# Router logits carried as eight extra columns of a residual, in a patch embedding, Mamba and mixture-of-experts kernel

**Profile.** The page is one execution under the profiler, slowest core; times in us unless marked ns, Lnnn a source line. Parts: engine busy times, 40 slices in busy tenths (PEclk is TensorE's granted clock), DMA queues, the critical chain, the costliest instruction groups (busy, mean ns, idle before and its releaser), DMA issues.

```text
span 247.1 us, 3740 instructions
## 1 busy us (share of the span) xinstructions
PE 218.6 (88%) x1339; PEld 149.8 (61%) x1349; DVE 151.3 (61%) x261; ACT 116.8 (47%) x216; POOL 127.4 (52%) x111
## 2 busy tenths in 40 slices
PE   8899999899898889877898899979999999999950
PEld 4775745454554455533564466846568888888830
DVE  0048788967999899989989892475924121212010
ACT  0220367667778796876867752230533322222210
POOL 4013100047899997999998995220000154444552
PEclk9997999999999999999999999985899999999995
DMA  7999500100000000000000000020002468786422
GB/s 237 315 243 335 199 0 0 37 3 1 0 0 0 4 0 0 0 1 3 1 0 0 0 3 0 0 74 0 4 0 65 162 147 226 207 212 185 86 22 23
DMA packets 9116, 17.26 MB, mean 70 GB/s; under 512 B 1880, under 2 KB 5960, under 8 KB 9002
## 3 DMA queue, kind: packets, MB, share of 16 engines
q1 hardware_dynamic: 5770, 14.45, 18.2%
q0 software_dynamic: 1664, 1.08, 4.6%
q10 hardware_dynamic: 1664, 1.50, 2.3%
HBM read 14.99 MB, written 1.81 MB: 68 GB/s over the span
## 4 chain that ended last, share of the span: by engine, by line
PE 66%; DVE 12%; issue 8%; ACT 5%; DMA 4%; POOL 2%; SPq 1%; DVEq 0%; POOLq 0%; ACTq 0%
PE ps L1214 14%; PE ps L1381 8%; PE ps L1177 5%; PE ps L1388 5%; PE ps L1350 4%; PE ps L1395 4%; DMA xT<-xT_dram 3%; DVE xT L884 3%; PE ps L1045 3%; ACT Cs L605 2%; PE ps L1064 2%; DVE ps L875 2%; PE ps L1397 2%; PE ps L1323 2%; PE ps L1183 2%
## 5 line engine op out<-in xcount | busy, mean ns | idle before, releaser
L425 POOL TENSOR_TENSOR hc<-xT,Cs 128x592 f32<-128x592 f32 x24 | 34.5, 1439 | 27.6 <-ACT Cs L605 26.2
L884 DVE TENSOR_TENSOR_SCAN xT<-dA,ps 128x592 f32<-128x592 f32 x36 | 48.5, 1374 | 0.4
L605 ACT ACTIVATE Cs<-ps 128x592 f32<-128x592 f32 x47 | 31.1, 662 | 22.2 <-PE ps L1177 19.2
L425 POOL TENSOR_TENSOR xT<-xT,Cs 128x592 f32<-128x592 f32 x23 | 33.9, 1494 | 4.6 <-issue 3.4
L1214 PE MATMUL ps<-hc,ident 128*128 128x296 f32 x96 | 28.9, 427 | 1.1 <-POOL hc L425 1.0
L875 DVE TENSOR_TENSOR ps<-mix,ps 128x592 f32<-128x592 f32 x36 | 27.0, 769 | 4.4 <-PE ps L1177 3.2
L599 ACT ACTIVATE dA<-mix,negA 128x576 f32<-128x576 f32 x36 | 27.7, 772 | 0.8 <-DVE mix L861 0.8
L1010 DVE TENSOR_TENSOR act<-dA,ps 128x352 f32<-128x352 f32 x16 | 8.3, 521 | 32.2 <-ACT dA L687 31.8
L1214 PE MATMUL ps<-xT,ident 128*128 128x296 f32 x88 | 27.2, 431 | 0.0
L1177 PE MATMUL ps<-cparts,sel 96*128 96x512 bf16 x88 | 18.5, 291 | 6.4 <-ACT Cs L605 6.3
L411 POOL TENSOR_TENSOR rst<-veps,halfpow 128x3 f32<-128x3 f32 (+2 forms) x8 | 7.3, 912 | 28.9 <-DVE veps L755 22.5
(11 more groups left out here) (194 smaller groups left out, 368.3 us busy)
## 6 DMA issues: line engine op xcount, KB each, us to landing
w<-W_dram SPq DMA_DIRECT2D x8, 768.0 KB, 4.4
w<-W_dram SPq DMA_DIRECT2D x8, 384.0 KB, 3.5
xT<-xT_dram SPq DMA_DIRECT2D x6, 320.0 KB, 4.9
sel<-sel_dram SPq DMA_DIRECT2D x1, 1152.0 KB, 15.9
tokW<-tokW_dram ACTq DMA_DIRECT2D x6, 96.0 KB, 5.1
w<-w_dram ACTq DMA_DIRECT2D x1, 438.0 KB, 13.3
out_dram<-h SPq DMA_DIRECT2D x4, 96.0 KB
out_dram<-zrow SPq DMA_DIRECT2D x2, 132.0 KB
```

The lines of the kernel that those rows point to most:

```text
L425: nc.gpsimd.tensor_tensor(hc[j], hs[j], Cs[j][:], ALU.mult).then_inc(s_hc[j], 1)
L605: nc.scalar.activation(Cs[j][:], across(COPIED), ACT.Copy).then_inc(s_Cs[j], 1)
L884: V.tensor_tensor_scan(hs[j], decayed, driven, 0.0, ALU.mult, ALU.add).then_inc(s_scan[j], 1)
```

**Timings so far.**

| what | value |
|---|---|
| median of 3 runs | 247.55 us (245.66 to 249.04) |
| profiled execution | 248.87 us, span of the trace 247.1 us |
| PE busy | 218.6 us, 88% of the span |
| DVE busy | 151.3 us, 61% |
| POOL busy | 127.4 us, 52% |
| ACT busy | 116.8 us, 47% |
| chain that ended last | PE 66%, DVE 12%, issue 8%, ACT 5%, DMA 4%, POOL 2% |

**Computes.**

```python
h = tok_embed(x)                        # patches @ W.T + b, layer norm; class token in front: 592 x 192
def attn(x):                            # bottleneck 96, two directions
    z = x @ down_W + down_b
    fwd = ln(mamba(z, f_...));  bwd = ln(mamba(z[:, ::-1], b_...))   # scan over 592 tokens, 16 states
    return (fwd + bwd[:, ::-1]) @ up_W + up_b
h = h + attn(layernorm(h))
def ffn(x):                             # 8 experts, top 2, capacity 88
    logits = x @ Wg                     # 592 x 8
    scores, idx = top_k(logits, 2);  weights = softmax(scores)
    # the tokens of each expert in order of arrival, up to the capacity
    # out += weights * (W2[e] @ (a * silu(b))) with (a, b) = W1[e] @ token
    return out
h = h + ffn(layernorm(h))
```

**Patch.** The router's logits are linear in the residual up to the tile's own scale: with the mean over the channels taken out of the gate's weights (`wgc`), only the factor of the normalisation is left, which changes no order. So `h0` and the up-projection weights get eight more columns. Their token part is made by two products for each tile, one tile in each of the scan groups 4 to 8; the weights' parts are made in groups 1, 3 and 10; ScalarE copies them and GpSimd combines them, in those groups and in group 8. Behind the scan the top-2 selection reads the eight columns of `h0`; the second set of transposes and the logit products are gone. ScalarE instead of VectorE normalises, with a factor and a bias that GpSimd finishes, and the two half-precision parts are made in two batches of tiles. The difference of the two scores is scaled afterwards. Of the zero products, a loop of 12 behind the up-projections and one of 8 behind the logits become one loop of 4 that waits for the residual.

```diff
-        h0 = sb("h0", [P, TILES, D])
+        h0 = sb("h0", [P, TILES, WIDE])
+        h0d = h0[:, :, 0:D]
...
-        upg = sb("upg", [BN, 2, D])
+        upg = sb("upg", [BN, 2, WIDE])
+        upl = sb("upl", [BN, LATE])
+        mean192 = sb("mean192", [BN, BN])
+        gmean = sb("gmean", [BN, E])
+        wgc = sb("wgc", [BN, 2, E])
+        upw = sb("upw", [BN, E])
+        deviation = sb("deviation", [P, TILES])
+        early_lg = sb("early_lg", [P, TILES * E])
+        shift_lg = sb("shift_lg", [P, E])
+        nmr = sb("nmr", [P, TILES])
...
+            sp.dma_start(upl[:], a["upl"]).then_inc(s_late, 16)
...
+                if g == 1:
+                    pool.wait_ge(s_lc, 1)
+                    nc.gpsimd.tensor_tensor(wgc[:], w96[:, W_G:W_G + 2 * E].rearrange("p (k e) -> p k e", k=2),
+                                            gmean[:, None, :].broadcast_to([BN, 2, E]), ALU.subtract).then_inc(s_lw, 1)
+                    nc.gpsimd.tensor_tensor(deviation[:], veps[:, :, 1], rst[:, :, 1], ALU.mult).then_inc(s_lw, 1)
+                if g == 8:
+                    pool.wait_ge(s_lc, 5)
+                    pool.wait_ge(s_lw, 2)
+                    lg0 = early_lg[:].rearrange("p (t e) -> p t e", e=E)
+                    nc.gpsimd.tensor_tensor(lg0, lg0, deviation[:].rearrange("p (t o) -> p t o", o=1).broadcast_to([P, TILES, E]),
+                                            ALU.mult).then_inc(s_lw, 1)
+                if g == 10:
+                    pool.wait_ge(s_lc, 6)
+                    pool.wait_ge(s_lw, 3)
+                    nc.gpsimd.tensor_tensor(h0[:, :, D:WIDE], lg0, shift_lg[:, None, :].broadcast_to([P, TILES, E]),
+                                            ALU.add).then_inc(s_lw, 1)
...
+                pool.wait_ge(s_rr, b + 1)
+                lo, hi = tiles[0], tiles[-1] + 1
+                nc.gpsimd.tensor_tensor(nmr[:, lo:hi], nmr[:, lo:hi], rst[:, lo:hi, 0], ALU.mult).then_inc(s_nm, 1)
...
+            def copy_router_parts(g):
+                def keep(out, rows, width, scale=1.0, at=0):
+                    nc.scalar.activation(out, ps[0:rows, 7, ROUTER + at:ROUTER + at + width], ACT.Copy, scale=scale).then_inc(s_lc, 1)
+
+                if g == 1:
+                    keep(gmean[:], BN, E)
+                elif g == 3:
+                    keep(upw[:], BN, E)
+                    for d in range(2):
+                        keep(upg[:, d, D:WIDE], BN, E, col96[:, 3 + d:4 + d])
+                elif g == 8:
+                    keep(early_lg[:], P, TILES * E)
+                elif g == 10:
+                    keep(shift_lg[:], P, E, at=TILES * E)
+
             def copy_C(g, j):
                 act.wait_ge(s_C[j], g + 1)
                 if g > 0:
                     act.wait_ge(s_hc[j], g)
+                if j == 1:
+                    copy_router_parts(g)
...
-            for t in range(3):
-                act.wait_ge(s_xt, t + 1)
-                nc.scalar.activation(xfT[:, t], ps[0:DK, FFN_BANK[t], 0:2 * P].rearrange("p (k c) -> p k c", k=2), ACT.Copy).then_inc(s_xtc[0], 1)
-            act.wait_ge(s_x2, TILES)
-
-            nc.scalar.activation(xhi[:, :, 0:D], zn[:], ACT.Copy, scale=SPLIT).then_inc(s_xh, 1)
-            act.wait_ge(s_m, 1)
+            for b, tiles in enumerate(BATCHES):
+                act.wait_ge(s_nm, b + 1)
+                for t in tiles:
+                    nc.scalar.activation(zn[:, t, :], h0[:, t, 0:D], ACT.Identity, bias=nmr[:, t:t + 1],
+                                         scale=rst[:, t, 0:1]).then_inc(s_x2, 1)
+                act.wait_ge(s_x2, tiles[-1] + 1)
+                lo, hi = tiles[0], tiles[-1] + 1
+                nc.scalar.activation(xhi[:, lo:hi, 0:D], zn[:, lo:hi], ACT.Copy, scale=SPLIT).then_inc(s_xh, 1)
+            act.wait_ge(s_m, 2)
             nc.scalar.activation(em[:], dm[:], ACT.Exp).then_inc(s_em, 1)
-            act.wait_ge(s_xrr, 1)
-            nc.scalar.activation(xlo[:, :, 0:D], xr[:], ACT.Copy).then_inc(s_xl, 1)
+            for b, tiles in enumerate(BATCHES):
+                act.wait_ge(s_xrr, b + 1)
+                lo, hi = tiles[0], tiles[-1] + 1
+                nc.scalar.activation(xlo[:, lo:hi, 0:D], xr[:, lo:hi], ACT.Copy).then_inc(s_xl, 1)
...
+            def negate_mean(tiles):
+                lo, hi = tiles[0], tiles[-1] + 1
+                step(V.tensor_scalar(nmr[:, lo:hi], mv[:, lo:hi, 0, 0], -1.0, None, ALU.mult))
+
             for b, tiles in enumerate(BATCHES):
                 for t in tiles:
                     dve.wait_ge(s_upB, in_bank(t))
                     dve.wait_ge(s_v, half[t])
                     V.scalar_tensor_tensor(h0[:, t, :], up_at(0, 4, t), rst[:, t, 1:2], h0[:, t, :], ALU.mult, ALU.add).then_inc(s_res, 1)
                 dve.wait_ge(s_res, tiles[-1] + 1)
-                spread(tiles, 0, lambda t: h0[:, t, :])
+                spread(tiles, 0, lambda t: h0[:, t, 0:D])
+                negate_mean(tiles)
                 add_eps(tiles, 0, s_ver)
-            for b, tiles in enumerate(BATCHES):
-                dve.wait_ge(s_rr, b + 1)
-                normalise(tiles, 0, s_x2)
-            for t in range(3, TILES):
-                dve.wait_ge(s_xt, t + 1)
-                V.tensor_copy(xfT[:, t], ps[0:DK, FFN_BANK[t], 0:2 * P].rearrange("p (k c) -> p k c", k=2)).then_inc(s_xtc[1], 1)
             dve.wait_ge(s_route, 80)
             rev = kcon[:, None, K_REV:K_REV + E].broadcast_to([P, TILES, E])
             cmp = kcon[:, K_CMP:K_CMP + TILES * E].rearrange("p (t e) -> p t e", e=E)
-            lgt = ps[:, 4, 0:TILES * E].rearrange("p (t e) -> p t e", e=E)
-            dve.wait_ge(s_lgp, 1)
+            lgt = h0[:, :, D:WIDE]
             for k in range(TOP):
                 src = (lgt, lg2[:])[k]
                 link(V.tensor_reduce(mx[:, k, :], src, AX.X, ALU.max))
...
                 else:
                     ins.then_inc(s_oh, 1)
             V.tensor_tensor(dm[:], mx[:, 1, :], mx[:, 0, :], ALU.subtract).then_inc(s_m, 1)
-            dve.wait_ge(s_xh, 1)
-            V.scalar_tensor_tensor(xr[:], zn[:], SPLIT, xhi[:, :, 0:D], ALU.mult, ALU.subtract).then_inc(s_xrr, 1)
+            for b, tiles in enumerate(BATCHES):
+                dve.wait_ge(s_xh, b + 1)
+                lo, hi = tiles[0], tiles[-1] + 1
+                V.scalar_tensor_tensor(xr[:, lo:hi], zn[:, lo:hi], SPLIT, xhi[:, lo:hi, 0:D], ALU.mult, ALU.subtract).then_inc(s_xrr, 1)
+            dve.wait_ge(s_m, 1)
+            V.tensor_tensor(dm[:], dm[:], rst[:, :, 0], ALU.mult).then_inc(s_m, 1)
...
+            def router_parts(g):
+                def at(rows, col=0):
+                    return ps[0:rows, 7, ROUTER + col:ROUTER + col + E]
+
+                if g == 1:
+                    pe.wait_ge(s_zr, 2)
+                    for k in range(2):
+                        mm(at(BN), mean192[:], w96[:, W_G + k * E:W_G + (k + 1) * E], start=k == 0, stop=k == 1)
+                elif g == 3:
+                    pe.wait_ge(s_lw, 1)
+                    pe.wait_ge(s_late, 32)
+                    for k in range(2):
+                        mm(at(BN), upl[:, L_UPT + k * BN:L_UPT + (k + 1) * BN], wgc[:, k, :], start=k == 0, stop=k == 1)
+                elif 4 <= g < 4 + TILES:
+                    t = g - 4
+                    pe.wait_ge(s_lc, 4)
+                    for k in range(2):
+                        mm(at(P, t * E), znT[:, t, k, :], wgc[:, k, :], start=k == 0, stop=k == 1)
+                elif g == 10:
+                    mm(at(P, TILES * E), bsumP[:], upw[:], start=True, stop=False)
+                    for k in range(2):
+                        mm(at(P, TILES * E), upl[:, L_UB + k * P:L_UB + (k + 1) * P], wgc[:, k, :], start=False, stop=k == 1)
+
             def copied_C(g, j):
                 if j == 1:
                     pe.wait_ge(s_Bs, g + 1)
...
                     pe.wait_ge(s_Cs[j - 1], g + 1)
                 elif g > 0:
                     pe.wait_ge(s_Cs[3], g)
+                if j == 1:
+                    router_parts(g)
...
+            pe.wait_ge(s_lc, 4)
             for t in range(TILES):
-                mm(ps[:, 2 if t == 4 else 6 + t // 2, (t % 2) * D:(t % 2 + 1) * D], yF[:, t * P:(t + 1) * P], upg[:, 0, :],
+                mm(ps[:, 2 if t == 4 else 6 + t // 2, (t % 2) * WIDE:(t % 2 + 1) * WIDE], yF[:, t * P:(t + 1) * P], upg[:, 0, :],
                    start=True, stop=True).then_inc(s_upF, 1)
             pe.wait_ge(s_sqB, 2)
             for t in range(TILES):
...
             last.then_inc(s_vB, 1)
             pe.wait_ge(s_yB, 2)
             for t in range(TILES):
-                mm(ps[:, 4 if t == 4 else t // 2, (t % 2) * D:(t % 2 + 1) * D], yB[:, t * P:(t + 1) * P], upg[:, 1, :],
+                mm(ps[:, 4 if t == 4 else t // 2, (t % 2) * WIDE:(t % 2 + 1) * WIDE], yB[:, t * P:(t + 1) * P], upg[:, 1, :],
                    start=True, stop=True).then_inc(s_upB, 1)
             pe.wait_ge(s_vm, 2)
-            keep_warm(12, 5)
-
```

(62 more changed lines are left out.)

**Predicted.** The prediction took a serial path behind the scan to set the pace, with scan engines nearly full: 247.55 - 6 + 2 + 1 + 0.2 = 244.8 us, between 241.5 and 248.2.

**Effect.** Run time went down by 0.72%.

The changed kernel takes 244.84 us (median of 20 runs, 243.94 to 246.47). The kernel before, timed again in as many runs, takes 246.64 us (245.66 to 249.25). The ratio is 0.9928, with a 95% interval of 0.9908 to 0.9947: faster by 0.7%, or 1.8 us. A second trace of the kernel before, further down, shows where its 2.2 us lie.

A forecast was written before the change was run, and what follows sets the result against it.

The forecast's parts named there:

- the gathers start 6 us earlier: Behind the scan: normalising, transposes, copies and logit products leave the serial path, so gathers start some 6 us earlier.
- The 0.3 us that the forecast added behind the first maximum: From first maximum to first gather: score-gap scaling and two split operations add about 0.3 us to the old 5.4 us.
- The starting value: Whole kernel before the change: 247.55 us, from which the forecast subtracted the saving and to which it added costs.
- the two costs: Given back from the saving: 2 us of added work showing in the scan, 1 us for gathers beginning at half clock.
- 0.2 us for which the forecast names no work: Last term of the forecast sum: plus 0.2 us, listed without saying where in the kernel it arises.
- 2 of the scan's possible 6 us show: In the scan: 17 products (3.5 us), six copies and four GpSimd operations (up to 2.5 us), partly hidden; 2 us show.
- 1 us for gathers at half clock: At the gathers: TensorE does less beforehand, so gathers that begin sooner may begin at half clock, costing 1 us.

**Why the time came out near the forecast, and which step missed.**

The main cause of the measured 1.8 us is that the router logits left the serial path behind the scan: the first gather comes 22.99 us behind the last scan in every trace of the changed kernel and its variants, against 27.90 us in an execution of the kernel before near its median (246.33 us; median 246.64). In those 27.90 us, 5.04 us lay between the last variance and the first maximum of the top-2 selection, taken up by normalising, transposes, copies and logit products; in the changed kernel the first maximum starts before the variance has ended. Of the 4.9 us saved, 1.7 us go back to the scan, and 0.9 and 1.3 us, in the two traces of the changed kernel, to the part from the first gather to the end, where the gathers now begin at half clock. That leaves -2.3 and -1.9 us. The executions of these traces differ by 2.2 us (246.33 against 244.09 and 244.12). The medians differ by less, 1.8 us, as both traces of the changed kernel are of executions 0.7 us below its median; what the others have more was not traced.

1. **The forecast had the gathers start 6 us earlier. That step missed: 4.9 us in an execution near the median.** The mechanism was right: the top-2 selection now starts 0.07 us behind the start of the last variance, where it waited for normalising, transposes, copies and products. The size was read from one trace, and that trace was of an execution above the median (248.87 against 246.64 us), in which TensorE stood at half clock from 164.9 to 175.2 us. Measured from it, the path fell by 6.36 us. Traced again, in an execution of 246.33 us, the same kernel had the half clock for 6.8 us only; its logit products were faster, and its path from the last scan to the first gather was 27.90 instead of 29.35 us. What the change removed was for a part TensorE work at half clock, and its price depended on when the clock fell. The 0.3 us that the forecast added behind the first maximum, for the scaled score gap and the split operations, did not appear: 5.35 us from there to the first gather, 5.37 before.

2. **The starting value was 0.9 us too high.** The forecast subtracted from 247.55 us, the median of three runs; twenty runs give 246.64. This and the gain taken 1.1 us too large nearly cancel, and with the two costs sized about right the forecast of 244.8 us met the measured 244.84. So it was partly by luck that the number was met: the forecast gain (2.75 us) was not the measured gain (1.8 us). The sum also holds 0.2 us for which the forecast names no work; no run shows such a term.

3. **The forecast had 2 of the scan's possible 6 us show. It was 1.73 to 1.77 us.** The 6 us were about right as the additions' own length: in the kernel before with these additions alone the 17 products take 0.17 to 0.22 us each by their starts, 3.5 us in all, and the copies and GpSimd operations, for which the forecast had no row, 0.17 to 0.28 us each, 2.2 us in all. That 2 of them would show was a guess. The scan takes 99.2 instead of 97.46 us in the changed kernel, and 99.23 us in the kernel before with these additions alone and its old logits kept, so they cost this by themselves. In the changed kernel the scan operations are nearly as long as before (medians of 1379 and 1391 ns against 1379 and 1364), and they spread from 47.9 to 147.1 us:

```profile
L938 DVE TENSOR_TENSOR_SCAN xT<-dA,ps x36: 1357/1379/1387, 47.9 to 145.8; 128x592 f32<-128x592 f32 x36
L938 DVE TENSOR_TENSOR_SCAN xT<-ps,dBu x12: 1364/1391/1393, 55.3 to 147.1; 128x592 f32<-128x592 f32 x12
```

Rows from scan group 5 (counted from 0) show one way in which they cost time. In the kernel before, in its second trace, ScalarE's copy of C waits 0.33 us for TensorE:

```profile
94.64 0.66 ACT L605 ACTIVATE Cs<-ps 128x592 f32<-128x592 f32 x1 [0.33 <-PE ps L1177]
...
95.43 1.44 POOL L425 TENSOR_TENSOR hc<-xT,Cs 128x592 f32<-128x592 f32 x1
```

In the changed kernel two router products (four records of 8 columns) stand ahead of the product that it waits for, and it waits 0.77 us:

```profile
94.93 0.58 PE L1273 MATMUL ps<-wgc,znT 96*128 96x8 f32 x4
...
95.82 0.66 ACT L655 ACTIVATE Cs<-ps 128x592 f32<-128x592 f32 x1 [0.77 <-PE ps L1234]
...
96.61 1.44 POOL L439 TENSOR_TENSOR hc<-xT,Cs 128x592 f32<-128x592 f32 x1 [0.40 <-issue]
```

GpSimd's product with C starts 0.13 us behind the end of the copy in both; before the change it did so without idling, and in the changed kernel it stands idle for 0.40 us first. So the delay is passed on to GpSimd; whether it reaches the scan by the same way in every group was not followed. The scan start times of the two traces drift apart by 0.32 us in group 1 and by 0.43 and 0.38 us around groups 4 and 5, and not at all in group 3, although that group has two products and three copies more. The rest comes later, 0.35 us up to group 9 and 0.22 us in the last group. So spreading the work hid most of it, and not all.

4. **The forecast took 1 us for gathers at half clock. The traces of the changed kernel give 0.9 and 1.3 us.** From the first gather to the end the changed kernel takes 72.17 and 72.54 us in its two traces, 72.84 with twelve zero products put back and 72.64 with the four left out; the kernel before took 71.26 in its second trace, and the variant with 32 zero products instead of 8 between the up-projections and the gathers, where the gathers ran at full clock, 71.00. The first four began the gathers at half clock and kept it for 2.4, 3.3, 3.7 and 3.6 us; they took 1.17, 1.54, 1.84 and 1.64 us more than the 71.00, about half of that time each. With the clock kept up the whole kernel took 243.64 us (six runs), against 244.78 us for the changed kernel beside it, though the scatter of the runs does not exclude that they are equal. The Trainium skill, page "TensorE: Matmul & The Clock Gate", section "The HAM clock gate", says that "the default state is throttled, and activity releases the throttle". The traces agree as far as they go, with the clock at 1.00 from the scan through the gathers when zero products filled the gaps.

5. **The change of the zero products has no effect of its own that shows.** Without the four behind the scan the kernel took 245.39 us, with twelve more it took 244.97, and both begin the gathers at half clock; neither differs from the changed kernel's 244.84 us by more than the runs scatter. Only when the gaps were nearly closed did the clock stay up.

What stays open: which of the scan's additions (products, copies or GpSimd operations) makes how much of the 1.7 us was not tried one by one. Why the clock falls earlier or later from one execution to the next is not shown either.

**What to carry to other kernels.**

Before a saving is priced from one trace, compare that execution's own time with the median: if it lies 2 us above, find where, and look at the granted clock of the stretch to be removed. Work taken from a serial path and spread over a full pipeline can cost a part of its length there, here 1.7 of some 6 us; and the stage behind the shortened path starts with the clock that the path leaves it. If TensorE waits much on that path, a few zero products need not help: here only the variant that left almost no gap kept the clock up.

**What the runs showed of the hardware.**

The same kernel kept the half clock for 6.8 us behind the scan in one execution and for 10.2 us in another. From 166 to 167 us of the shorter one TensorE was busy the whole time, with transposes and logit products, and the granted clock was 0.50. The clock dipped near 22 us in five of the eight traces, where only zero products ran: those took 5.8 to 6.2 us there from the first to the last, against 4.3 to 4.5 us in the other three traces, and the first scan came at 48.7 to 49.4 us instead of 47.6 to 47.9. Sixteen zero products (12, then 4) followed by 2.63 us without work did not keep the clock: it fell at 168.2 us, shortly before the position products began at 168.6. Twenty-four, with idle times of 0.51 us between the two groups and 0.91 us behind them, kept it.
